# The experts' first product of an MoE layer as three products of high parts and rests

## The chip, the cores and the metric

The kernel runs on one core of a Trainium2 chip. Its time is device microseconds of one execution, and the median of several executions is given. The engines are PE (matrix products, with its own weight loads, PEld), DVE (VectorE), ACT (ScalarE), POOL (GpSimd, which here issues the indirect DMAs) and SP (which issues plain DMAs).

## What is computed

A graph network over 12500 nodes with 256 channels is followed by a mixture of experts. The change touches only the experts:

```python
x = x + _L0_gnn_ref(_layernorm(x, axis=-1), edge_index, edge_weight, ...)
x = x + _L0_ffn_ref(_layernorm(x, axis=-1)[None], ...)[0]

# _L0_ffn_ref: E = 8 experts, K = 2 of them per token, D = 256, H = 512
xn = (x - mu) * jax.lax.rsqrt(var + EPS) * gamma + beta
logits = jnp.einsum('bsd,de->bse', xn, Wr) + br
top_vals, top_idx = jax.lax.top_k(logits, K)
w = jax.nn.softmax(top_vals, axis=-1)
for e in range(E):
    h = jax.nn.gelu(jnp.einsum('bsd,dh->bsh', xn, W1[e]) + b1[e], approximate=False)
    y_e = jnp.einsum('bsh,hd->bsd', h, W2[e]) + b2[e]
    y = y + y_e * w_full[..., e, None]
```

Each token goes to two of eight experts, so there are 25000 pairs of token and expert (a few more with padding). All data are fp32.

## The kernel before

The stages up to the routing (two rounds of message sums, norms, the router) are the same in both kernels and take the first 4.4 ms. They leave a table in DRAM that lists, expert after expert, the rows of the tokens with their weights. `run_experts` then works through FFN_TILES = 105 tiles of TILE = 256 rows. Tiles of one expert follow each other. The loop has 13 rounds of 8 tiles, and the last tile is written out behind it.

The five engines each run a program of their own, written in a fixed order, and meet through counters (semaphores). In the step of tile s they do this:

- SP waits until scatters of the expert before have landed where a new expert begins (L1789 to L1791), counts `s_turn` up (L1792), and loads the table of tile s+6.
- POOL waits for `s_turn` and for each half of `result`, and scatters tile s with addition into `out`, in two indirect DMAs of 128 rows (L1824). Then it gathers the rows of tile s+5 in two indirect DMAs (L1807). Four tiles of rows are held.
- PE transposes the rows of tile s+2 (L1850), makes the first product of tile s+1 (L1865) and the second of tile s (L1878).
- ACT scales the transposed rows of tile s+2 into `xT` (L1910), applies Gelu to tile s+1 in PSUM (L1918), and multiplies `yb` of tile s by the router's weights into `result` (L1926).
- DVE copies the expert's W1 of tile s+2 into `w1_tile` (L1954), splits the hidden values of tile s+1 into `hT_high` and `hT_low` (L1964 and L1966, two halves), and adds b2 to the second product of tile s, into `yb` (L1974).

The first product is 8 matmuls of fp32 operands, 128 x 128 by 128 x 256. The second is already three products of parts in the format fp32r: high by high, high by rest, rest by high, which makes 24 matmuls of 256 columns. The parts of W2 were made once, in the stage before: ACT makes the high part of each expert's W2 (L1421, L1424), and DVE subtracts it (L1679). POOL then still scatters routing entries (L1508).

Most tiles are double-buffered over s (the index q or k % 2). PE's wait for a buffer of `ps_1` is `s_hT_low` of two tiles before, that of ACT for `result` is the landing of the scatter of tile s-2.

Of the kernel before, what the change touches and what calls it, by code (L numbers as in the profile page):

```python
# [1729 lines left out]
def run_experts(nc, d, t):  # L1730
# [3 lines left out]
    with phase(nc, "ffn") as (sb, ps, sem, ctx):  # L1734
# [6 lines left out]
        w1_tile = sb("w1_tile", [P, 2, CG * HIDDEN], F32)  # L1741
# [12 lines left out]
        s_w1_tile = sem("s_w1_tile")  # L1754
# [86 lines left out]
        def _(pe):  # L1841
# [15 lines left out]
            def first_product(s, q):  # L1857
                pe.wait_ge(s_xT, s * CG + CG)
                pe.wait_ge(s_w1_tile, s + 1)

                if not isinstance(s, int) or s > 1:
                    pe.wait_ge(s_hT_low, s * 2)
                for hg in range(HG):
                    for g in range(CG):
                        last = pe.matmul(ps_1[:, q, hg, :],  # L1865
                                         w1_tile[:, q, g * HIDDEN + hg * P:g * HIDDEN + (hg + 1) * P],
                                         xT[:, q, g * TILE:(g + 1) * TILE], start=(g == 0), stop=(g == CG - 1))
                    if hg % 2 == 1:
                        last.then_inc(s_one, 1)
# [29 lines left out]
        def _(act):  # L1899
# [3 lines left out]
            def scale_rows(s, q):  # L1903
# [5 lines left out]
                for g in range(CG):  # L1909
                    act.activation(xT[:, q, g * TILE:(g + 1) * TILE], ps_x[:, q, g * TILE:(g + 1) * TILE], ACT.Identity, bias=t["beta"][:, g:g + 1],  # L1910
                                   scale=t["gamma"][:, g:g + 1]).then_inc(s_xT, 1)

# [15 lines left out]

            scale_rows(0, 0)
            scale_rows(1, 1)  # L1930
            activate(0, 0)

            def tile(i, s, k):
                if not isinstance(s, int):
                    scale_rows(s + 2, k % 2)
                    activate(s + 1, (k + 1) % 2)
                weigh(i, s, k)
# [4 lines left out]
        def _(dve):  # L1942
# [14 lines left out]
            def split_hidden(s, q):  # L1957
                for half in range(2):
                    a, b = half * 2, half * 2 + 2
                    dve.wait_ge(s_hidden, s * HG + b)  # L1960

                    if half == 0 and (not isinstance(s, int) or s > 1):
                        dve.wait_ge(s_two, s)
                    dve.tensor_copy(hT_high[:, q, a:b, :], ps_1[:, q, a:b, :]).then_inc(s_hT_high, 1)  # L1964
                    dve.wait_ge(s_hT_high, s * 2 + half + 1)
# [145 lines left out]
```

## Time and profile before

| | |
|---|---|
| median of 3 runs | 5158.47 us (5158.16 to 5162.58) |
| the profiled execution | 5151.87 us, its span 5150.2 us |
| granted TensorE clock, mean over the span | 0.766 |
| busy over the span | PE 74%, POOL 72%, PEld 66%, DVE 61%, ACT 16% |
| the experts' stage | from about 4413 us of the span to its end |

In the profile a row names the line, the engine, the operation, what it writes and what it reads. An idle time stands with what ended it, and "issue" there means that the engine waited for nothing that the profile shows. An fp32 matmul leaves two records for each instruction of the program, an fp32r matmul one. A PE record's duration contains the pipeline's latency, so the rate of matmuls is read from the starts of successive records and not from their durations. Averages over the whole span say little here, since the experts are its last seventh.

### The profile page before, as it was taken

What the parts mean: (1) busy time and instruction counts of PE and PEld (TensorE: products, weight loads), DVE (VectorE), ACT (ScalarE), POOL (GpSimd) and SP (SyncE); (2) the same over time, 40 slices, a digit from 0 to 9 for tenths busy, and PEclk for the clock granted to TensorE, in tenths of its full rate; (3) what the DMA queues carried; (4) which work ended last, traced back from release to release, by engine and by line L of the source; (5) the groups of instructions that cost most, each with busy time, mean ns of one, the idle gap of its engine ahead of it and who ended that gap; (6) DMA issues with size and microseconds to landing.
All of it is one profiled execution on the core that took longest, in us unless ns stands there. A gap on an engine that the chain in (4) does not pass through costs nothing. (4 is left out here: it accounts for less than half of the span.)

```text
span 5150.2 us, 124465 instructions
## 1 busy us (share of the span) xinstructions
PE 3819.5 (74%) x20040; PEld 3396.7 (66%) x20041; DVE 3117.1 (61%) x9213; ACT 818.4 (16%) x1832; POOL 3723.7 (72%) x3766
## 2 busy tenths in 40 slices
PE   8677777777777775777777777777777476699998
PEld 6566666666666664666666666666666366699998
DVE  6555555555555556655555555555555688566665
ACT  4000000000000001500000000000000365344444
POOL 3677777777777775677777777777777367677787
PEclk9777777777777776877777777777777655899999
DMA  6343333333333332344333333333333276345444
GB/s 215 114 110 109 109 109 109 109 109 109 109 110 109 109 109 84 111 110 110 109 109 110 109 109 109 109 109 109 109 109 109 73 201 155 53 77 79 78 78 75
DMA packets 318227, 559.35 MB, mean 109 GB/s; under 512 B 137057, under 2 KB 204033, under 8 KB 318018
## 3 DMA queue, kind: packets, MB, share of 16 engines
q0 software_dynamic: 190848, 449.23, 33.4%
q1 hardware_dynamic: 100098, 100.65, 7.4%
q10 hardware_dynamic: 27200, 8.60, 0.9%
q8 instruction: 26, 0.43, 0.0%
q14 instruction: 55, 0.45, 0.0%
HBM read 477.60 MB, written 80.47 MB: 108 GB/s over the span
## 5 line engine op out<-in xcount | busy, mean ns | idle before, releaser
L798 POOL DMA_INDIRECT c_messages<-h,c_indices x2996 | 2839.0, 948 | 930.6 <-issue 875.4
L845 PE MATMUL c_partial<-c_onehot,c_messages 128*128 128x128 f32 x12504 | 2545.3, 363 | 1056.7 <-DMA c_messages<-h,c_indices 535.6
L845 PEld LDWEIGHTS c_partial<-c_onehot,c_messages 128*128 128x128 f32 x12504 | 2202.8, 261 | 1390.7 <-DVE c_onehot L863 785.2
L896 DVE TENSOR_TENSOR sums<-sums,c_partial 128x256 f32 x3126 | 1315.8, 421 | 1551.3 <-PE c_partial L845 1459.0
L863 DVE TENSOR_SCALAR c_onehot<-iota,edge_dst,edge_w 128x128 f32<-128x128 f32 x3136 | 1137.5, 363 | 0.1
L784 ACT ACTIVATE sums<-c_z,columns 128x192 f32 x256 | 93.8, 417 | 3667.4 <-DVE z_stats L870 3444.7
L1824 POOL DMA_INDIRECT out<-ffn_result,ffn_table x210 | 335.8, 1599 | 89.2 <-issue 36.0
L1865 PE MATMUL ffn_ps<-ffn_xT,ffn_w_tile 128*128 128x256 f32 x1680 | 382.2, 381 | 0.0
L1865 PEld LDWEIGHTS ffn_ps<-ffn_xT,ffn_w_tile 128*128 128x128 f32 x1680 | 312.7, 191 | 38.6
L1807 POOL DMA_INDIRECT ffn_rows<-tokens,ffn_table x218 | 238.6, 1095 | 67.9 <-issue 62.5
L1508 POOL DMA_INDIRECT table<-rt_entry,rt_slot x196 | 188.1, 960 | 101.8 <-issue 55.9
L1878 PE MATMUL ffn_ps<-ffn_w_high,ffn_hT_high 128*128 x840 | 257.0, 306 | 0.0
L1964 DVE CAST ffn_hT_high<-ffn_ps 128x512 fp32r<-128x512 f32 x210 | 145.1, 691 | 178.3 <-ACT ffn_ps L1918 176.4
L1878 PE MATMUL ffn_ps<-ffn_w_high,ffn_hT_low 128*128 x840 | 237.1, 282 | 0.0
L1878 PE MATMUL ffn_ps<-ffn_w,ffn_hT_high 128*128 x840 | 237.0, 282 | 0.0
L824 PE MATMUL c_z<-sums,w 128*128 x1024 | 215.0, 359 | 0.0
L824 PEld LDWEIGHTS c_z<-sums,w 128*128 128x128 f32 x1024 | 195.7, 222 | 0.0
L1918 ACT ACTIVATE ffn_ps<-ffn_ps,ffn_b1T 128x256 f32<-128x256 f32 x420 | 169.8, 444 | 65.3 <-PE ffn_ps L1865 65.3
L1878 PEld LDWEIGHTS ffn_ps<-ffn_w_high,ffn_hT_high 128*128 128x128 f32 x840 | 160.2, 191 | 2.7
L1878 PEld LDWEIGHTS ffn_ps<-ffn_w,ffn_hT_high 128*128 128x128 f32 x840 | 160.2, 191 | 2.7
L1878 PEld LDWEIGHTS ffn_ps<-ffn_w_high,ffn_hT_low 128*128 128x128 f32 x840 | 160.2, 191 | 0.0
L1966 DVE TENSOR_TENSOR ffn_hT_low<-ffn_ps,ffn_hT_high 128x512 fp32r<-128x512 f32 x210 | 145.2, 691 | 7.2
(188 smaller groups left out, 2440.7 us busy)
## 6 DMA issues: line engine op xcount, KB each, us to landing
c_messages<-h SPq DMA_DIRECT2D x8320, 1.0 KB
c_messages<-h ACTq DMA_DIRECT2D x8320, 1.0 KB
c_messages<-h,c_indices POOLq DMA_INDIRECT x2996
x<-in_x SPq DMA_DIRECT2D x28, 896.0 KB, 4.7
h<-pi_h SPq DMA_DIRECT2D x14, 896.0 KB
out<-rt_x SPq DMA_DIRECT2D x14, 896.0 KB
tokens<-rt_tokens SPq DMA_DIRECT2D x14, 896.0 KB
h<-ph_h SPq DMA_DIRECT2D x24, 512.0 KB
```

The lines of the kernel that those rows point to most:

```text
L798: pool.indirect_dma_start(messages[:, k, :], None, source, bass.IndirectOffsetOnAxis(ap=indices[:, k:k + 1], axis=0)).then_inc(s_message[k ...
L824: last = pe.matmul(z[:, co, :], t["w2"][:, k, co * P:(co + 1) * P], sums[:, k, bass.ds(chunk * Z_COLS, Z_COLS)], start=(k == 0), stop=(k = ...
L845: last = pe.matmul(partial[:, k % TURN_BANKS, g * P:(g + 1) * P], messages[:, slot, g * P:(g + 1) * P], onehot[:, k % TURN_ONEHOTS, :], st ...
L863: return dve.tensor_scalar(onehot[:, slot, :], t["iota"][:], t["edge_dst"][:, bass.ds(step, 1)], t["edge_w"][:, bass.ds(step, 1)], ALU.is_ ...
L896: dve.tensor_tensor(where, where, partial[:, k % TURN_BANKS, 0:C].rearrange("p (g n) -> p g n", g=CG), ALU.add).then_inc(s_added, 1)
L1508: pool.indirect_dma_start(d["table"], bass.IndirectOffsetOnAxis(ap=slot[:, b, c, j:j + 1], axis=0), entry[:, b, c, j, :], None).then_inc(s ...
L1807: pool.indirect_dma_start(rows[:, row_slot, h, :], None, d["tokens"], bass.IndirectOffsetOnAxis(ap=table[:, k, h, 0:1], axis=0)).then_inc( ...
L1824: pool.indirect_dma_start(d["out"], bass.IndirectOffsetOnAxis(ap=table[:, k, h, 0:1], axis=0), result[:, k % 2, h, :], None, compute_op=AL ...
L1865: last = pe.matmul(ps_1[:, q, hg, :], w1_tile[:, q, g * HIDDEN + hg * P:g * HIDDEN + (hg + 1) * P], xT[:, q, g * TILE:(g + 1) * TILE], sta ...
L1878: last = pe.matmul(ps_2[:, q, h, :], rows_part[:, q, hg, h * P:(h + 1) * P], w_part[:, bass.ds(e * (HG * C) + hg * C, C)], start=(hg == 0 ...
L1918: act.activation(ps_1[:, q, hg, :], ps_1[:, q, hg, :], ACT.Gelu, bias=b1T[:, bass.ds(e * HG + hg, 1)]).then_inc(s_hidden, 1)
L1966: dve.tensor_tensor(hT_low[:, q, a:b, :], ps_1[:, q, a:b, :], hT_high[:, q, a:b, :].bitcast(F32), ALU.subtract).then_inc(s_hT_low, 1)
```

## The change

The first product is written like the second: three products of fp32r parts. `w1_tile` goes. Instead ACT makes `w1_high` from W1 and `xT_high` from `xT` by copies into fp32r, and DVE makes `w1_low` and `xT_low` by subtraction. The order of the programs changes with it: DVE's step of tile s is now `low_rows(s+2)`, the first half of `split_hidden(s+1)`, `bias_two(s)`, the second half of `split_hidden(s+1)`, and `low_weight(s+3)`. ACT's step has `high_weight(s+3)` between Gelu and the weighing.

```diff
             def first_product(s, q):
-                pe.wait_ge(s_xT, s * CG + CG)
-                pe.wait_ge(s_w1_tile, s + 1)
+                pe.wait_ge(s_xT_low, s + 1)
+                pe.wait_ge(s_w1_low, s + 1)
...
+                parts = ((w1_high, xT_high), (w1_high, xT_low), (w1_low, xT_high))
                 for hg in range(HG):
                     for g in range(CG):
-                        last = pe.matmul(ps_1[:, q, hg, :],
-                                         w1_tile[:, q, g * HIDDEN + hg * P:g * HIDDEN + (hg + 1) * P],
-                                         xT[:, q, g * TILE:(g + 1) * TILE], start=(g == 0), stop=(g == CG - 1))
+                        for n, (w_part, x_part) in enumerate(parts):
+                            last = pe.matmul(ps_1[:, q, hg, :],
+                                             w_part[:, q, g * HIDDEN + hg * P:g * HIDDEN + (hg + 1) * P],
+                                             x_part[:, q, g * TILE:(g + 1) * TILE],
+                                             start=(g == 0 and n == 0), stop=(g == CG - 1 and n == 2))
...
+                act.wait_ge(s_xT, s * CG + CG)
+                act.activation(xT_high[:, q, :], xT[:, q, :], ACT.Copy).then_inc(s_xT_high, 1)
+
+            def high_weight(s, q):
+                e = act.value_load(t["tile_expert"][0:1, bass.ds(s, 1)], min_val=0, max_val=E - 1)
+
+                if not isinstance(s, int) or s > 1:
+                    act.wait_ge(s_one, s * 2 - 2)
+                act.activation(w1_high[:, q, :], w1[:, bass.ds(e * (CG * HIDDEN), CG * HIDDEN)], ACT.Copy
+                               ).then_inc(s_w1_high, 1)
...
                     scale_rows(s + 2, k % 2)
                     activate(s + 1, (k + 1) % 2)
+                    high_weight(s + 3, (k + 1) % 2)
                 weigh(i, s, k)
...
-            def take_weight(s, q):
+            def low_weight(s, q):
                 e = expert_of(s)
...
-                if not isinstance(s, int) or s > 1:
-                    dve.wait_ge(s_one, s * 2 - 2)
-                dve.tensor_copy(w1_tile[:, q, :], w1[:, bass.ds(e * (CG * HIDDEN), CG * HIDDEN)]
-                                ).then_inc(s_w1_tile, 1)
...
+                dve.wait_ge(s_w1_high, s + 1)
+                dve.tensor_tensor(w1_low[:, q, :], w1[:, bass.ds(e * (CG * HIDDEN), CG * HIDDEN)],
+                                  w1_high[:, q, :].bitcast(F32), ALU.subtract).then_inc(s_w1_low, 1)
+
+            def low_rows(s, q):
+
+                dve.wait_ge(s_xT_high, s + 1)
+                dve.tensor_tensor(xT_low[:, q, :], xT[:, q, :], xT_high[:, q, :].bitcast(F32),
+                                  ALU.subtract).then_inc(s_xT_low, 1)
...
             def tile(i, s, k):
                 if not isinstance(s, int):
-                    take_weight(s + 2, k % 2)
-                    split_hidden(s + 1, (k + 1) % 2)
+                    low_rows(s + 2, k % 2)
+                    split_hidden(s + 1, (k + 1) % 2, 0)
                 bias_two(s, k % 2)
+                if not isinstance(s, int):
+                    split_hidden(s + 1, (k + 1) % 2, 1)
+                    low_weight(s + 3, (k + 1) % 2)
```

In DVE's program, one step of the loop (a tile in the middle of a round) reads as follows before, where `ffn_w_8846` is the held W1 of all experts. Rows of register work are left out.

```order
L1954 COPY ffn_w_tile<-ffn_w_8846 128x1024
...
L1964 CAST ffn_hT_high<-ffn_ps 128x512
...
L1966 TENSOR_TENSOR ffn_hT_low<-ffn_ps,ffn_hT_high 128x512
...
L1964 CAST ffn_hT_high<-ffn_ps 128x512
...
L1966 TENSOR_TENSOR ffn_hT_low<-ffn_ps,ffn_hT_high 128x512
...
L1974 TENSOR_TENSOR ffn_yb<-ffn_ps,ffn_b 128x512
```

The same step of DVE in the changed kernel:

```order
L1982 TENSOR_TENSOR ffn_xT_low<-ffn_xT,ffn_xT_high 128x512
...
L1991 CAST ffn_hT_high<-ffn_ps 128x512
...
L1993 TENSOR_TENSOR ffn_hT_low<-ffn_ps,ffn_hT_high 128x512
...
L2001 TENSOR_TENSOR ffn_yb<-ffn_ps,ffn_b 128x512
...
L1991 CAST ffn_hT_high<-ffn_ps 128x512
...
L1993 TENSOR_TENSOR ffn_hT_low<-ffn_ps,ffn_hT_high 128x512
...
L1976 TENSOR_TENSOR ffn_w_low<-ffn_w_8846,ffn_w_high 128x1024
```

The copy has gone, two subtractions with both inputs in SBUF have come, and the second half of the split stands behind the addition of b2.

In ACT's program, the changed step of a tile, from the weighing of the tile before on:

```order
L1945 ACTIVATE ffn_result<-ffn_yb,ffn_table 128x256 x2
...
L1919 ACTIVATE ffn_xT<-ffn_ps_x,beta,gamma 128x256 x2
...
L1922 ACTIVATE ffn_xT_high<-ffn_xT 128x512
...
L1937 ACTIVATE ffn_ps<-ffn_ps,ffn_b1T 128x256
...
L1929 ACTIVATE ffn_w_high<-ffn_w_8846 128x1024
```

Between L1919 and the four Gelus of L1937 stands one new ACTIVATE, and behind them the other, ahead of the next weighing. POOL's and SP's programs are the same but for their line numbers.

## Rows read from the trace of the kernel before

**Rows 1.** Windows: length; busy PE, PEld, DVE, ACT, POOL; TensorE clock; DMA share, GB/s.

```profile
4500.00:5100.00 600.00, 600.00 (x3905) 563.24 (x3904) 366.31 (x533) 295.49 (x710) 479.54 (x356) 1.00 0.50 78
```

**Rows 2.** Timeline of PE over one tile: start us, us, operation.

```profile
4514.56 0.60 PE L1850 MATMUL ffn_ps_x<-ident,ffn_rows 128*128 128x128 f32 x4
4515.00 3.62 PE L1865 MATMUL ffn_ps<-ffn_xT,ffn_w_tile 128*128 128x256 f32 x16
...
4518.57 0.28 PE L1878 MATMUL ffn_ps<-ffn_w,ffn_hT_high 128*128 x1
...
4521.32 0.60 PE L1850 MATMUL ffn_ps_x<-ident,ffn_rows 128*128 128x128 f32 x4
```

**Rows 3.** Timeline of POOL, three tiles around the start of a new expert.

```profile
4530.55 1.62 POOL L1824 DMA_INDIRECT out<-ffn_result,ffn_table  x1 [0.40 <-ACT ffn_result L1926]
...
4537.95 1.61 POOL L1824 DMA_INDIRECT out<-ffn_result,ffn_table  x1 [1.29 <-SPq L1792]
...
4541.74 1.01 POOL L1807 DMA_INDIRECT ffn_rows<-tokens,ffn_table  x1 [0.30 <-issue]
4543.06 0.98 POOL L1807 DMA_INDIRECT ffn_rows<-tokens,ffn_table  x1 [0.30 <-issue]
4544.35 1.63 POOL L1824 DMA_INDIRECT out<-ffn_result,ffn_table  x1 [0.30 <-issue]
...
4550.79 1.62 POOL L1824 DMA_INDIRECT out<-ffn_result,ffn_table  x1 [0.30 <-issue]
```

**Rows 4.** Timeline of POOL and DVE where a gather and DVE's copy overlap.

```profile
4624.21 1.50 POOL L1807 DMA_INDIRECT ffn_rows<-tokens,ffn_table  x1 [0.30 <-issue]
...
4624.16 0.69 DVE L1954 COPY ffn_w_tile<-ffn_w 128x1024 f32 x1 [0.44 <-issue]
```

**Rows 5.** Groups of the loop's steps, 4436.0 to 5125.4 us: busy us, mean ns, idle before.

```profile
L1824 POOL DMA_INDIRECT out<-ffn_result,ffn_table x204 | 326.2, 1599 | 85.9 <-issue 34.5 <-ACT ffn_result L1926 32.5 <-SPq L1792 18.8
L1807 POOL DMA_INDIRECT ffn_rows<-tokens,ffn_table x204 | 225.1, 1103 | 62.2 <-issue 58.5 <-ACT ffn_result L1926 3.7
```

**Rows 6.** Timeline of POOL: first scatter of tile 0 and of tile 102.

```profile
4436.03 1.63 POOL L1824 DMA_INDIRECT out<-ffn_result,ffn_table  x1 [10.29 <-ACT ffn_result L1926]
...
5125.45 1.62 POOL L1824 DMA_INDIRECT out<-ffn_result,ffn_table  x1 [0.42 <-ACT ffn_result L1926]
```

**Rows 7.** Timeline in the stage before: W2's parts beside POOL's scatters.

```profile
4382.45 0.96 POOL L1508 DMA_INDIRECT table<-rt_entry,rt_slot  x1 [0.30 <-issue]
4382.52 1.04 ACT L1421 ACTIVATE ffn_w_high<-ffn_w 128x1024 fp32r<-128x1024 f32 x1
...
4384.51 1.22 DVE L1679 TENSOR_TENSOR ffn_w<-ffn_w,rt_ps_y 128x1024 fp32r<-128x1024 f32 x1 [0.67 <-ACT rt_ps_y L1424]
4384.97 0.96 POOL L1508 DMA_INDIRECT table<-rt_entry,rt_slot  x1 [0.30 <-issue]
```

**Rows 8.** Timeline of DVE and ACT in the tile of rows 2.

```profile
4514.87 0.69 DVE L1974 TENSOR_TENSOR ffn_yb<-ffn_ps,ffn_b 128x512 f32<-128x512 f32 x1 [0.61 <-PE ffn_ps L1878]
4515.82 0.69 DVE L1954 COPY ffn_w_tile<-ffn_w 128x1024 f32 x1 [0.26 <-issue]
4518.23 0.69 DVE L1964 CAST ffn_hT_high<-ffn_ps 128x512 fp32r<-128x512 f32 x1 [1.72 <-ACT ffn_ps L1918]
4518.96 0.69 DVE L1966 TENSOR_TENSOR ffn_hT_low<-ffn_ps,ffn_hT_high 128x512 fp32r<-128x512 f32 x1
...
4515.68 0.91 ACT L1926 ACTIVATE ffn_result<-ffn_yb,ffn_table 128x256 f32<-128x256 f32 x2 [2.87 <-DVE ffn_yb L1974]
4516.49 1.00 ACT L1910 ACTIVATE ffn_xT<-ffn_ps_x,beta,gamma 128x256 f32<-128x256 f32 x2
4517.39 0.81 ACT L1918 ACTIVATE ffn_ps<-ffn_ps,ffn_b1T 128x256 f32<-128x256 f32 x2
```

**Rows 9.** Timeline: the stage's second gather, and PE's first use of its rows.

```profile
4414.76 0.97 POOL L1807 DMA_INDIRECT ffn_rows<-tokens,ffn_table  x1 [0.31 <-issue]
...
4417.60 0.69 PE L1850 MATMUL ffn_ps_x<-ident,ffn_rows 128*128 128x128 f32 x2 [43.87 <-DMA ffn_rows<-tokens,ffn_table]
```

More of the change, by code:

```diff
@@ L1740, in run_experts @@
         xT = sb("xT", [P, 2, CG * TILE], F32)
-        w1_tile = sb("w1_tile", [P, 2, CG * HIDDEN], F32)
+        xT_high = sb("xT_high", [P, 2, CG * TILE], F32R)
+        xT_low = sb("xT_low", [P, 2, CG * TILE], F32R)
+        w1_high = sb("w1_high", [P, 2, CG * HIDDEN], F32R)
+        w1_low = sb("w1_low", [P, 2, CG * HIDDEN], F32R)
         hT_high = sb("hT_high", [P, 2, HG, TILE], F32R)
@@ L1753, in run_experts @@
         s_xT = sem("s_xT")
-        s_w1_tile = sem("s_w1_tile")
+        s_xT_high = sem("s_xT_high")
+        s_xT_low = sem("s_xT_low")
+        s_w1_high = sem("s_w1_high")
+        s_w1_low = sem("s_w1_low")
         s_one = sem("s_one")
@@ L1927, in weigh @@
                                    scale=table[:, k, h, 1:2].bitcast(F32)).then_inc(s_result, 1)
+            high_weight(0, 0)
             scale_rows(0, 0)
+            high_weight(1, 1)
             scale_rows(1, 1)
             activate(0, 0)
+            high_weight(2, 0)
             def tile(i, s, k):
@@ L1947, in expert_of, with split_hidden @@
                 return dve.value_load(t["tile_expert"][0:1, bass.ds(s, 1)], min_val=0, max_val=E - 1)
-            def take_weight(s, q):
+            def low_weight(s, q):
                 e = expert_of(s)
-                if not isinstance(s, int) or s > 1:
-                    dve.wait_ge(s_one, s * 2 - 2)
-                dve.tensor_copy(w1_tile[:, q, :], w1[:, bass.ds(e * (CG * HIDDEN), CG * HIDDEN)]
-                                ).then_inc(s_w1_tile, 1)
[L1957 to L1965, printed above, removed]
-                    dve.tensor_tensor(hT_low[:, q, a:b, :], ps_1[:, q, a:b, :], hT_high[:, q, a:b, :].bitcast(F32),
-                                      ALU.subtract).then_inc(s_hT_low, 1)
+                dve.wait_ge(s_w1_high, s + 1)
[5 more added lines that the diff above has]
+                                  ALU.subtract).then_inc(s_xT_low, 1)
+            def split_hidden(s, q, half):
+                a, b = half * 2, half * 2 + 2
+                dve.wait_ge(s_hidden, s * HG + b)
+                if half == 0 and (not isinstance(s, int) or s > 1):
+                    dve.wait_ge(s_two, s)
+                dve.tensor_copy(hT_high[:, q, a:b, :], ps_1[:, q, a:b, :]).then_inc(s_hT_high, 1)
+                dve.wait_ge(s_hT_high, s * 2 + half + 1)
+                dve.tensor_tensor(hT_low[:, q, a:b, :], ps_1[:, q, a:b, :], hT_high[:, q, a:b, :].bitcast(F32),
+                                  ALU.subtract).then_inc(s_hT_low, 1)
             def bias_two(s, q):
```

10 lines of the change are left out of this document (7 added, 3 removed).

## The prediction

> **What bounds the kernel now.** I read the busy times of the experts' stage first. Over 600 us PE is busy all the time at a granted clock of 1.00, the 2.4 GHz level, while DVE has 61%, ACT 49% and POOL 80% [rows 1]. So PE sets the pace. The whole-span shares hide this, since the change touches only the last seventh of the span.
>
> Next I read one tile of PE as starts, not durations. From transposes to transposes it takes 4521.32 - 4514.56 = 6.76 us [rows 2]. The four transposes take 4515.00 - 4514.56 = 0.44 us. The second product's last 23 matmuls run from 4518.57 to 4521.32, 0.1196 us each. What is left for the first product's 16 records is 4518.57 - 4515.00 less one fp32r matmul, 3.45 us: 0.43 us for each of the 8 fp32 matmuls, as much as 3.6 fp32r ones.
>
> Then I asked which engine is next, and there the share misleads. An indirect DMA on POOL is followed by 0.30 us that the profile calls issue, whatever is waiting. POOL's busy 80% is therefore nearly a full engine. In rows 3 POOL falls behind, because at tile 15 a new expert starts and it has to wait 1.29 us for SP's turn. After that it works without a free moment, and its own pace can be read: 4544.35 - 4537.95 = 6.40 us and 4550.79 - 4544.35 = 6.44 us for a tile. The reader is to see that every idle time there is 0.30. I take 6.42 us as POOL's cycle when nothing lengthens its DMAs.
>
> In the whole stage the second gather of a tile is longer than that. All gathers are 1103 ns in the mean [rows 5] where an undisturbed pair is 1.01 and 0.98 [rows 3]. The longest, 1.50 us, lies beside DVE's copy of W1 [rows 4]. The excess is 204 x 1.103 - 204 x 0.995 = 22 us over 102 tiles, 0.22 us a tile, so POOL's cycle with the copy is 6.42 + 0.22 = 6.64 us, just inside PE's 6.76.
>
> **The change, part by part.** PE: the 8 fp32 matmuls go (3.45 us), and 24 fp32r matmuls of the same 128 x 128 by 128 x 256 come at 0.1196, 2.87 us. PE's tile becomes 0.44 + 48 x 0.1196 = 6.18 us, 0.58 us less. The price is that of L1878, where the moving and the held operand have the same sizes, so I see no reason for another.
>
> DVE: the copy of 1024 elements goes (0.69 us). `low_weight` is the operation of L1679, 1024 elements with both inputs in SBUF: 1.22 us [rows 7]. `low_rows` has 512; every DVE operation on 512 here takes 0.69 [rows 8]. DVE's tile is then 1.22 + 6 x 0.69 = 5.36 us. To it come a hand-over of 0.04 for each of some six waits on its own or others' results (4518.96 - 4518.23 - 0.69), and 0.26 for the register work ahead of `low_weight`, as ahead of the copy [rows 8]: about 5.9 us.
>
> ACT: `high_weight` is 1.04 us, as L1421 [rows 7]. `xT_high` has 512 elements, between the 0.51 of 256 (L1926's pair takes 0.91, overlapped) and 1.04; I take 0.7. From the weighing to the end of the first two Gelus ACT takes 4517.39 + 0.81 - 4515.68 = 2.5 us, and two more Gelus take 0.8 [rows 8]. With 1.75 of new work and 0.3 of waits that is some 5.4 us.
>
> The order of the waits, with T the start of the transposes. `yb` of the tile before starts at T + 0.31 and ends at T + 1.0; `result` starts at T + 1.12 and `xT` at T + 1.93 (4514.87, 4515.68 and 4516.49 less 4514.56). `xT_high` can run from T + 3.0 to 3.7. DVE meanwhile makes the second half of the split (to T + 2.5) and `low_weight` (to T + 4.0), then `low_rows` (to 4.7), and the first half of the next split (to 6.2). The next `yb` is due at T + 6.18 + 0.31 = 6.5. So the half moved behind `bias_two` is done at T + 2.5, while PE needs it only at T + 0.44 + 2.87 = 3.3. Each of these waits is covered, by 0.3 us at the narrowest (DVE ahead of `yb`). If that cover were gone, DVE's 5.9 plus what it lost would be the tile.
>
> POOL: none of its instructions changes, but the copy that lengthened gathers is gone. Its cycle is 6.42 us. That is more than PE's 6.18, DVE's 5.9 and ACT's 5.4: POOL becomes the bound. PE will wait for gathered rows instead. I looked for a loop through both that could be longer. From the end of a gather its rows land within 4417.60 - 4414.76 - 0.97 = 1.9 us [rows 9]; the tile two before it leaves PE 6.2 us later, its scatter starts 2.5 us after that, and 6.1 us later the gather three tiles on has ended. That is 16.7 us for three tiles, 5.6 a tile, so nothing but POOL's own work binds.
>
> **Does a subtraction hold up POOL as the copy does?** This decides the sign. The rows say no. At 4384.51 DVE begins a subtraction of 1024 with both inputs in SBUF, at 4384.97 a POOL scatter begins inside it with 0.76 us still to run, and it takes 0.96 us like one beside nothing [rows 7]. It is one of eight scatters that began during L1679, and the others are alike. Neither did L1679 grow. I take zero, and as the other end a lengthening in proportion to the copy's: 0.22 x (1.22 + 0.69) / 0.69 = 0.61 us a tile. The Trainium skill (page "SBUF — State Buffer", section "SBUF: two separate sides") says that VectorE and GpSimd share a pair of ports, which a VectorE copy of fp32 within SBUF takes for its whole duration, and so does an instruction with two SBUF inputs, against a GpSimd operation that reads SBUF. On the copy the trace agrees (1.50 beside 0.98). By the second half the subtractions would delay each indirect DMA that begins inside them, and the result would be rival B; rows 7 show no such delay.
>
> **The sum.** The steps from the first scatter of tile 0 to that of tile 102 last 5125.45 - 4436.03 = 689.4 us [rows 6]. Six of these 102 cycles hold a start of an expert where POOL waits over a microsecond, 1.29 the first of them; that cycle, with an undisturbed gather, is 4537.95 - 4530.55 = 7.40 [rows 3]. It stays, since it waits for a landing counted from POOL's own scatter. After the change: 96 x 6.42 + 6 x 7.40 = 660.7 us. The gain is 28.7 us. Ahead of it the first tile has two more operations on its path (`xT_high` and `low_rows`, 0.7 each) and a shorter first product (0.6): under 1 us. The last two tiles wait for landings as before. The profiled execution would go from 5151.87 to 5123.2; it lies 6.6 us below the median of the runs shown, and I take the difference over to it: 5158.5 - 28.7 = 5129.8 us.
>
> **The rivals.** What a measurement can tell from no change here is about 0.2%, 10 us, the bounds being 5148 and 5169.
>
> A (the forecast): POOL binds at 6.42. It gives 5130, with 5123 to 5137 for a cycle of 6.35 (both gathers at 0.98) to 6.49 (as much above). Chance 0.66.
>
> B, the other side: the two subtractions delay POOL's DMAs by 0.61 us a tile. The cycle is 7.03, the steps last 102 x 7.03 + 6 = 723 us, the time is 5192. It turns into slower once they cost more than 6.76 - 6.48 = 0.28 us a tile plus 0.1 for the threshold; at 0.3 to 0.4 it is 5160 to 5170. For it speaks that the copy did this; against it rows 7. Chance 0.10, of which 0.08 slower.
>
> C: the chain ACT, DVE, PE does not close in 6.42. The order is tight: `low_rows` needs `xT_high`, the next split needs `low_rows`, `yb` stands behind it, and the other half behind `yb`. Were each of the seven hand-overs 0.1 instead of 0.04 and `xT_high` late by 0.3, DVE's tile would be 6.6: 5158.5 - 102 x (6.76 - 6.6) = 5142. At 6.7 it is 5152, no change. Chance 0.14, a third of it within 0.2%.
>
> D: POOL isn't the bound either, because its 0.30 shrinks when work is queued, and PE's 6.18 shows. That is 102 x 0.58 = 59 us, 5099. Against it: in rows 3 work was queued, and the idle time stayed 0.30. Chance 0.05.
>
> E: the change doesn't buy PE anything: fp32r matmuls of this operand order run slower than L1878's, at 0.144 or more. It gives 5158. Against it stands that both shapes are equal. Chance 0.05.
>
> **How the numbers follow.** The time is A's, 5130. Faster is A, D, two thirds of C and a little of B: 0.66 + 0.05 + 0.10 + 0.01 = 0.82. Within 0.2%: E, a third of C, a tenth of B: 0.10. Slower: 0.08. The range runs from A's lower end, a little below, to C's upper part: 5117 to 5150. It leaves out D, B and a part of E and C, about 0.2.
>
> **What would show it.** In the profile after, a window of the stage has POOL's indirect DMAs with 0.30 us ahead of nearly all of them, gathers at 1.01 and 0.98, and PE below 100% (6.18 / 6.45 = 96%) with its waits at L1856 for the gathered rows. PE's fp32r matmuls start 0.12 us apart in both products. L1976 takes 1.22 and L1982 0.69. If gathers or scatters are longer beside L1976, it is B; if PE waits for `s_xT_low` or `s_hT_low`, it is C. Wrong would be, above all, an idle time on POOL other than 0.30, or landings so late that PE's loop over three tiles passes 19.3 us.

## The result and the profile after

The changed kernel takes 5190.52 us (median of 4, 5187.19 to 5192.95), beside 5160.39 us for the kernel before in the same rounds. The ratio is 1.0058, 95% interval 1.0044 to 1.0073: slower by some 30 us, where 28.7 us faster had been forecast. The profiled execution took 5187.19 us, its span is 5185.5 us.

The window of the stage that answers to [rows 1] (length; busy PE, PEld, DVE, ACT, POOL; clock; DMA share, GB/s):

```profile
4500.00:5100.00 600.00, 540.89 (x4396) 524.27 (x4395) 438.12 (x592) 428.24 (x844) 494.28 (x339) 1.00 0.48 74
```

PE is no longer full (600 then, 541 now), at the same granted clock of 1.00, and POOL has risen from 479.5 to 494.3 with fewer instructions. The first row of PE's waits (engine, line, what is waited for; total us, times, longest) says for what PE stands still, gathered rows:

```profile
PE ffn_ps_x L1856 <- DMA ffn_rows<-tokens,ffn_table: 59.1, 84, 1.7
```

That is 84 times in a window of some 85 tiles, so the bound has moved to POOL as forecast. But POOL's groups (busy us, mean ns, idle before) show another POOL than the forecast's:

```profile
L1830 POOL DMA_INDIRECT out<-ffn_result,ffn_table x170 | 271.8, 1599 | 54.5 <-issue 52.0 <-SPq L1798 2.2 <-PE ffn_ps_x L1856 0.3
L1813 POOL DMA_INDIRECT ffn_rows<-tokens,ffn_table x169 | 223.1, 1320 | 51.5 <-issue 50.9 <-SPq L1798 0.3 <-ACT ffn_result L1945 0.3
```

Scatters are unchanged at 1599 ns. Gathers are 1320 ns, more than the 1103 of before [rows 5], where 995 had been forecast. Nearly every idle time is "issue". The timeline of POOL over a part of one tile:

```profile
4607.29 1.62 POOL L1830 DMA_INDIRECT out<-ffn_result,ffn_table  x1 [0.30 <-issue]
...
4611.11 1.73 POOL L1813 DMA_INDIRECT ffn_rows<-tokens,ffn_table  x1 [0.30 <-issue]
```

And that of DVE in this tile and the one before:

```profile
4603.58 1.22 DVE L1976 TENSOR_TENSOR ffn_w_low<-ffn_w,ffn_w_high 128x1024 fp32r<-128x1024 f32 x1 [0.23 <-issue]
4604.72 0.69 DVE L1982 TENSOR_TENSOR ffn_xT_low<-ffn_xT,ffn_xT_high 128x512 fp32r<-128x512 f32 x1
...
4610.72 1.23 DVE L1976 TENSOR_TENSOR ffn_w_low<-ffn_w,ffn_w_high 128x1024 fp32r<-128x1024 f32 x1 [0.23 <-issue]
```

The first gather of the tile begins at 4611.11, inside the subtraction that runs from 4610.72 to 4611.95 and has 0.84 us to go. It takes 1.73, which is 0.72 more than the 1.01 of a gather beside nothing. The gather of the tile before began at 4604.07, 0.73 before the end of `low_weight`, and took 1.62, 0.61 more. So the subtraction that was priced at nothing costs POOL, the bound, more than half a microsecond in each of these two tiles. This is rival B's mechanism.

Over the stage, from the first scatter of tile 0 to that of tile 102, in POOL's timeline:

```profile
4438.35 1.63 POOL L1830 DMA_INDIRECT out<-ffn_result,ffn_table  x1 [8.06 <-ACT ffn_result L1945]
...
5160.95 1.62 POOL L1830 DMA_INDIRECT out<-ffn_result,ffn_table  x1 [0.30 <-issue]
```

These 102 steps last 722.6 us, 7.08 a tile. The sum had 660.7 and rival B 723. Before, they were 689.4 [rows 6].

Each DMA_INDIRECT of the stage in this trace can be compared with the DVE operations at its side. 101 gathers began inside `low_weight`. It had 0.777 us to go in the mean, and they took 0.641 us longer than 1.01 or 0.98: what is left, less 0.136. (The 101 leave out one gather that began 0.01 us after the start of `low_weight`, at 5079.64. It was not longer, and neither was one at 4450.77 that began 0.04 us after it; for every other one of the loop the difference is 0.12 to 0.14.) 65 DMAs began before a `low_weight` that then started beside them, and took 0.007 us longer, at most 0.03. This is the theory that the experiments had to test: **an indirect DMA that begins inside a DVE instruction with two SBUF inputs ends later by what is left of that instruction, less some 0.13 us. One that has begun already is not touched.** The rivals to it were the longer chain through ACT and DVE (C) and DVE's own load.

### The profile page after: what moved, and what is told of

The parts are those of the page before. It is cut to its first block and busy times, and to the rows that moved or that the text cites. A ratio compares the mean times of both kernels' runs of the same rounds, so it can differ in the third digit from the quotient of the medians.

```text
span 5185.5 us, 126988 instructions
## 1 busy us (share of the span) xinstructions
PE 3776.3 (73%) x20880; PEld 3381.9 (65%) x20881; DVE 3234.0 (62%) x9320; ACT 1003.0 (19%) x2045; POOL 3768.4 (73%) x3766
## 5 line engine op out<-in xcount | busy, mean ns | idle before, releaser
L1813 POOL DMA_INDIRECT ffn_rows<-tokens,ffn_table x218 | 282.6, 1297 | 68.0 <-issue 64.6
L1873 PE MATMUL ffn_ps<-ffn_xT_high,ffn_w_high 128*128 128x256 f32 x840 | 246.8, 294 | 0.0
L1887 PE MATMUL ffn_ps<-ffn_w_high,ffn_hT_high 128*128 x840 | 238.3, 284 | 2.3 <-DVE ffn_hT_low L1993 2.3
L1873 PE MATMUL ffn_ps<-ffn_xT_high,ffn_w_low 128*128 128x256 f32 x840 | 238.3, 284 | 0.0
L1873 PE MATMUL ffn_ps<-ffn_xT_low,ffn_w_high 128*128 128x256 f32 x840 | 238.0, 283 | 0.0
L1937 ACT ACTIVATE ffn_ps<-ffn_ps,ffn_b1T 128x256 f32<-128x256 f32 x420 | 166.5, 446 | 32.1 <-issue 14.4
L1873 PEld LDWEIGHTS ffn_ps<-ffn_xT_high,ffn_w_high 128*128 128x128 f32 x840 | 161.5, 192 | 0.4 <-DVE ffn_xT_low L1982 0.4
```

The costliest lines, as they stand in the source:

```text
L1813: pool.indirect_dma_start(rows[:, row_slot, h, :], None, d["tokens"], bass.IndirectOffsetOnAxis(ap=table[:, k, h, 0:1], axis=0)).then_inc( ...
L1873: last = pe.matmul(ps_1[:, q, hg, :], w_part[:, q, g * HIDDEN + hg * P:g * HIDDEN + (hg + 1) * P], x_part[:, q, g * TILE:(g + 1) * TILE], ...
L1887: last = pe.matmul(ps_2[:, q, h, :], rows_part[:, q, hg, h * P:(h + 1) * P], w_part[:, bass.ds(e * (HG * C) + hg * C, C)], start=(hg == 0 ...
L1937: act.activation(ps_1[:, q, hg, :], ps_1[:, q, hg, :], ACT.Gelu, bias=b1T[:, bass.ds(e * HG + hg, 1)]).then_inc(s_hidden, 1)
```

## The experiments

In the table "gathers" is the mean of the row that answers to L1813 in 4500:5100. It comes from the one profiled execution, whose span is in the last column, and the executions of one kernel can differ: in rows_input_psum the profiled one was the fastest by far. Ratios are to the kernel before in the same rounds.

| kernel | median us (runs) | ratio, interval | gathers ns | its profiled span |
|---|---|---|---|---|
| changed | 5190.52 (4) | 1.0058, 1.0044 to 1.0073 | 1320 | 5185.5 |
| second_input_psum | 5130.92 (4) | 0.9945, 0.9928 to 0.9962 | 997 | 5127.7 |
| weight_input_psum | 5139.60 (5) | 0.9961, 0.9946 to 0.9975 | 1034 | 5140.6 |
| early_low | 5199.94 (4) | 1.0075, 1.0058 to 1.0092 | 1330 | 5199.4 |
| before_add | 5165.46 (10) | 1.0011, 1.0001 to 1.0020 | 1149 | 5167.6 |
| four_pieces | 5141.49 (6) | 0.9967, 0.9954 to 0.9979 | 1098 | 5145.6 |
| rows_input_psum | 5187.91 (5) | 1.0060, 1.0043 to 1.0076 | 1031 | 5132.6 |
| rows_input_psum_again | 5179.77 (6) | 1.0043, 1.0027 to 1.0059 | 1051 | 5143.1 |
| two_of_three | 5155.09 (10) | 0.9992, 0.9983 to 1.0002 | 1116 | 5154.7 |
| parts_once | 5142.07 (8) | 0.9969, 0.9959 to 0.9980 | 1011 | 5139.3 |
| rows_first | 5164.97 (8) | 1.0023, 1.0013 to 1.0033 | 997 | 5160.7 |
| pieces_and_psum | 5134.73 (5) | 0.9957, 0.9944 to 0.9970 | 1039 | 5132.1 |

### The second input in PSUM

```diff
-                    act.activation(xT[:, q, g * TILE:(g + 1) * TILE], ps_x[:, q, g * TILE:(g + 1) * TILE], ACT.Identity, bias=t["beta"][:, g:g + 1],
+                    act.activation(ps_x[:, q, g * TILE:(g + 1) * TILE], ps_x[:, q, g * TILE:(g + 1) * TILE], ACT.Identity, bias=t["beta"][:, g:g + 1],
...
-                act.activation(xT_high[:, q, :], xT[:, q, :], ACT.Copy).then_inc(s_xT_high, 1)
+                act.activation(xT_high[:, q, :], ps_x[:, q, :], ACT.Copy).then_inc(s_xT_high, 1)
...
+                second, op = w1_high[:, q, :].bitcast(F32), ALU.subtract
+                if not isinstance(s, int):
+                    second, op = ps_1[:, q, :, :].rearrange("p a b -> p (a b)"), ALU.min
                 dve.tensor_tensor(w1_low[:, q, :], w1[:, bass.ds(e * (CG * HIDDEN), CG * HIDDEN)],
-                                  w1_high[:, q, :].bitcast(F32), ALU.subtract).then_inc(s_w1_low, 1)
+                                  second, op).then_inc(s_w1_low, 1)
...
-                dve.tensor_tensor(xT_low[:, q, :], xT[:, q, :], xT_high[:, q, :].bitcast(F32),
+                dve.tensor_tensor(xT_low[:, q, :], ps_x[:, q, :], xT_high[:, q, :].bitcast(F32),
                                   ALU.subtract).then_inc(s_xT_low, 1)
```

The rows' subtraction reads the scaled rows in PSUM, where ACT now leaves them. The weight's subtraction is replaced in the loop by a minimum with a PSUM operand of the same size, so the low part of W1 is not computed there. PE's wait ahead of the transposes goes by `s_xT_low`, since the rows now stay in PSUM until then. The number, size and order of instructions stay.

> The changed kernel with no two-SBUF VectorE instruction left in the loop: low_rows subtracts from the scaled rows in PSUM, and in the loop low_weight takes its second input from a free PSUM buffer (a minimum instead of a difference, so W1's rests are other numbers). Counts, sizes and order are kept. Theory (an indirect DMA that begins inside a VectorE instruction with both inputs in SBUF waits for its end): gathers fall from 1.32 us in the mean to 1.00, POOL's cycle from 7.08 to 6.42, the time from 5190 to about 5125 to 5135. Rival (the chain ACT, VectorE, TensorE in its new order is what lasts 7.1): no change, 5190.

Measured: 5130.92 us. The stage's window and POOL's gathers:

```profile
4500.00:5100.00 600.00, 590.73 (x4820) 574.88 (x4820) 479.89 (x650) 455.12 (x928) 480.72 (x370) 1.00 0.52 81
```

```profile
L1812 POOL DMA_INDIRECT ffn_rows<-tokens,ffn_table x184 | 183.5, 997 | 56.1 <-issue 50.6 <-ACT ffn_result L1944 4.0 <-SPq L1797 1.5
```

Gathers are 997 ns where 995 was forecast, scatters 1599 as before, and PE is busy for 98%. This is not a matter of another place in time: from the first scatter on, 59 gathers and 6 scatters begin inside the minimum, which takes the same 1.22 us, and none is longer by more than 0.01 us. POOL's timeline from one tile's first scatter to the next one's:

```profile
4603.48 1.61 POOL L1829 DMA_INDIRECT out<-ffn_result,ffn_table  x1 [0.30 <-issue]
...
4609.88 1.62 POOL L1829 DMA_INDIRECT out<-ffn_result,ffn_table  x1 [0.30 <-issue]
```

The tile takes 6.40 us. The 102 steps last 660.9 us here (5103.00 - 4442.13), where the sum of the prediction had 660.7. What has changed is the memory in which one input lies (and, for the weight, the arithmetic done on it), so the whole 60 us between the two kernels hang on that. The chain through ACT and DVE, with as many instructions as in the changed kernel, closes within 6.42 us: rival C falls, and so does DVE's load.

### Only the weight's input in PSUM

The edit of `low_weight` in the diff above alone; the low part of W1 is not computed in the loop.

> The changed kernel, in which low_weight alone takes its second input from PSUM (a minimum instead of a difference, so W1's rests are other numbers); low_rows still has two inputs in SBUF. Theory: only an indirect DMA that begins inside low_rows (0.69 us) still waits, a mean of at most 0.1 to 0.25 us a tile; the time is 5130 to 5150. If both subtractions counted in proportion to their length, a third of the loss would stay: 5150. Rival (chain): 5190.

Measured: 5139.6 us, gathers at 1034 ns. `low_weight` alone carries 51 of the 60 us. The rows' subtraction, with two SBUF inputs still, leaves 37 ns a gather.

This trace also shows how sharp the rule's edge is. Two second gathers that begin just behind the start of the rows' subtraction (POOL's timeline, then DVE's):

```profile
4681.68 0.98 POOL L1813 DMA_INDIRECT ffn_rows<-tokens,ffn_table  x1 [0.30 <-issue]
...
4688.12 1.49 POOL L1813 DMA_INDIRECT ffn_rows<-tokens,ffn_table  x1 [0.30 <-issue]
```

```profile
4681.66 0.74 DVE L1985 TENSOR_TENSOR ffn_xT_low<-ffn_xT,ffn_xT_high 128x512 fp32r<-128x512 f32 x1
...
4688.07 0.68 DVE L1985 TENSOR_TENSOR ffn_xT_low<-ffn_xT,ffn_xT_high 128x512 fp32r<-128x512 f32 x1
```

The one that begins 0.02 us behind it takes its usual time, and it is the subtraction that is longer. The one that begins 0.05 us behind it pays 0.51 us, and the subtraction nothing. All 30 such gathers divide so: 18 that begin up to 0.037 us behind pay at most 0.01 us, and the subtraction is 0.04 to 0.07 us longer, while 12 that begin 0.049 to 0.069 us behind pay 0.48 to 0.51 us. So it goes both ways, but what DVE can lose is small.

### The weight's subtraction one place earlier

```diff
+                    low_weight(s + 3, (k + 1) % 2)
                 bias_two(s, k % 2)
                 if not isinstance(s, int):
                     split_hidden(s + 1, (k + 1) % 2, 1)
-                    low_weight(s + 3, (k + 1) % 2)
```

> The changed kernel with one line moved: low_weight(s+3) stands ahead of bias_two(s) and not behind the second half of the split. Same work, full result. Theory: what counts is only whether an indirect DMA begins inside the subtraction. Ahead of bias_two it starts while VectorE waits for TensorE, at about the start of the first scatter; inside the 1.9 us between two starts it would cost nothing, and if it covers the start of a scatter it costs up to 1.1. I expect the gathers at 1.0 and the time at 5130 to 5165. Rival (lengthening in proportion to overlap): no change, since the overlap stays.

Measured: 5199.94 us, gathers at 1330 ns. The expectation was wrong, and the rows say why. A first gather in POOL's timeline, and the subtraction beside it in DVE's:

```profile
4606.13 1.77 POOL L1813 DMA_INDIRECT ffn_rows<-tokens,ffn_table  x1 [0.30 <-issue]
```

```profile
4605.79 1.22 DVE L1976 TENSOR_TENSOR ffn_w_low<-ffn_w,ffn_w_high 128x1024 fp32r<-128x1024 f32 x1 [0.40 <-ACT ffn_w_high L1929]
```

The place in the order did not move it in time. The subtraction now waits for ACT's high part, and begins at the same point of POOL's cycle as before, 0.34 us ahead of the first gather. Of 94 such gathers the lengthening was what is left less 0.119 (standard deviation 0.019), so the rule holds while my idea of where the instruction would land didn't.

### The kernel before with an addition in place of the copy

```diff
-                dve.tensor_copy(w1_tile[:, q, :], w1[:, bass.ds(e * (CG * HIDDEN), CG * HIDDEN)]
-                                ).then_inc(s_w1_tile, 1)
+                dve.tensor_tensor(w1_tile[:, q, :], w1[:, bass.ds(e * (CG * HIDDEN), CG * HIDDEN)], nothing[:],
+                                  ALU.add).then_inc(s_w1_tile, 1)
```

`nothing` is a tile of zeros in SBUF. The first product stays in fp32.

> The kernel before, in which the copy of W1's part (0.69 us) is written as an addition of zeros in SBUF (1.22 us, two SBUF inputs). TensorE's programme is unchanged. Theory: a DMA that begins inside it is lengthened by what is left of it less 0.13, up to 1.1 us; POOL's cycle goes from 6.64 to 6.42 + 0 to 0.9, so if a start falls inside, to 7.0 and the time to 5185; if none does, 5160 stays. Rival (the loss belongs to the new order of the chain): 5160.

Measured: 5165.46 us, ratio 1.0011 with an interval of 1.0001 to 1.0020, which is within what counts as no change. The two-input operation lengthens single DMAs here too, by up to 1 us (gathers in the mean 1149 ns), but the fp32 product hides most of it: PE is busy for 599.35 of the 600 us. By its time alone the run decides nothing, since the theory had named 5185 if a start fell inside the addition and 5160 if none did. By its rows it does: the 69 DMAs of the loop that began 0.05 us or more inside the addition, with over 0.13 us of it left, were longer by what was left less 0.127 (0.12 to 0.14).

### The subtraction in four pieces

```diff
-                dve.tensor_tensor(w1_low[:, q, :], w1[:, bass.ds(e * (CG * HIDDEN), CG * HIDDEN)],
-                                  w1_high[:, q, :].bitcast(F32), ALU.subtract).then_inc(s_w1_low, 1)
+                for j in range(4):
+                    cut = slice(j * (CG * HIDDEN // 4), (j + 1) * (CG * HIDDEN // 4))
+                    dve.tensor_tensor(w1_low[:, q, cut], w1[:, bass.ds(e * (CG * HIDDEN) + j * (CG * HIDDEN // 4), CG * HIDDEN // 4)],
+                                      w1_high[:, q, cut].bitcast(F32), ALU.subtract).then_inc(s_w1_low, 1)
```

PE waits for four counts a tile in place of one. Nothing is left out.

> The changed kernel with the weight's subtraction (1.22 us, two SBUF inputs) issued as four instructions of 256 elements each, same work and result. Theory: a DMA_INDIRECT that begins inside a VectorE instruction with two SBUF inputs ends later by what is left of that one instruction, less some 0.13 us. A piece lasts some 0.3 us, so at most 0.2 us is lost at a start: first gathers of a tile near 1.0 to 1.2 us in place of 1.6, POOL's cycle 6.45 to 6.65, time 5130 to 5145 us. Rival 1, the queue of descriptors waits until VectorE has a gap between such instructions, not for one of them: pieces that stand back to back act as one, gathers stay at 1.6, time 5190 us. Rival 2, VectorE's own order is what costs (its 5.9 us a tile becomes 6.1): 5190 us or more.

Measured: 5141.49 us, gathers at 1098 ns. A gather in POOL's timeline that begins inside the first piece, and the pieces in DVE's (one row for the four that stand back to back):

```profile
4868.20 1.21 POOL L1813 DMA_INDIRECT ffn_rows<-tokens,ffn_table  x1 [0.30 <-issue]
```

```profile
4868.10 1.43 DVE L1978 TENSOR_TENSOR ffn_w_low<-ffn_w,ffn_w_high 128x256 fp32r<-128x256 f32 x4 [0.23 <-issue]
```

One piece takes 0.42 us in the trace. At 4868.20 there are 0.32 left of the first piece and 1.33 of all four. The gather is 0.20 longer, so what counts is the one instruction and not the run of them. The same work costs POOL a third of what it did, though DVE has more to do. Part of the rest is the rows' subtraction, uncut, which now stands across the start of 48 second gathers and makes them 0.22 us longer in the mean.

### Only the rows' input in PSUM, twice

The first and third edits of the first diff, with the weight's subtraction as in the changed kernel. Nothing is left out.

> The changed kernel with the rows' subtraction alone reading its full-precision input in PSUM (ScalarE scales the turned rows in place there); the weight's subtraction stays as it is. Theory (only a DMA that begins inside such an instruction pays): the rows' subtraction stood across no start of a DMA in nearly all tiles of the changed kernel, so taking it away gives nothing: gathers stay at a mean near 1.32 us, time 5180 to 5195 us. Rival (every instruction with two SBUF inputs costs in proportion to its length): 0.69 of 1.91 us goes, a third of the loss, time near 5170 us.

Measured: four executions took 5187.7 to 5192.8 us, as the theory has it, and one took 5134.3. It is the profiled one. In it the weight's subtraction begins just behind the first gather's start (POOL's timeline, then DVE's):

```profile
4606.16 1.01 POOL L1812 DMA_INDIRECT ffn_rows<-tokens,ffn_table  x1 [0.30 <-issue]
```

```profile
4606.23 1.23 DVE L1975 TENSOR_TENSOR ffn_w_low<-ffn_w,ffn_w_high 128x1024 fp32r<-128x1024 f32 x1 [0.23 <-issue]
```

It starts 0.07 us after the gather and costs nothing, with both inputs in SBUF and 1.22 us long. So I ran the same kernel again.

> The kernel of rows_input_psum unchanged, in more executions. There one execution of five took 5134.3 us (its trace has the weight's subtraction beginning 0.07 us after the first gather's start, gathers mean 1.03 us) and four took 5188 to 5193 us. Theory (what counts is whether the gather begins inside the subtraction, and the tile's loop settles in one phase or the other): again two clusters near 5134 and 5188 us with nothing between but executions that change over on the way. Rival (something outside the kernel made one execution short): all executions near 5188 us, and the kernel before in the same rounds spreads as widely.

Measured: 5144.82, 5163.39, 5171.62, 5187.92, 5188.19 and 5191.10 us, while the kernel before stayed within 5154.13 to 5161.66. They are spread between 5134 and 5191 and not in two clusters. That the ones in between changed over on their way is shown for one of them: the trace of the 5144.82 one has both cycles. From POOL's timeline late in the stage, gathers before and after it changes, and from DVE's the subtraction beside the last of them:

```profile
5010.39 1.01 POOL L1812 DMA_INDIRECT ffn_rows<-tokens,ffn_table  x1 [0.30 <-issue]
...
5016.78 1.01 POOL L1812 DMA_INDIRECT ffn_rows<-tokens,ffn_table  x1 [0.30 <-issue]
5018.10 1.12 POOL L1812 DMA_INDIRECT ffn_rows<-tokens,ffn_table  x1 [0.30 <-issue]
...
5087.20 1.56 POOL L1812 DMA_INDIRECT ffn_rows<-tokens,ffn_table  x1 [0.30 <-issue]
...
5094.17 1.68 POOL L1812 DMA_INDIRECT ffn_rows<-tokens,ffn_table  x1 [0.31 <-issue]
```

```profile
5093.74 1.22 DVE L1975 TENSOR_TENSOR ffn_w_low<-ffn_w,ffn_w_high 128x1024 fp32r<-128x1024 f32 x1 [0.23 <-issue]
```

The tile takes 5016.78 - 5010.39 = 6.39 us in one phase and 5094.17 - 5087.20 = 6.97 in the other, in one execution of one program. That what counts is how DVE's instruction stands to the start of the DMA is shown by this more plainly than by any edit.

### Two of the first product's three products

```diff
-                parts = ((w1_high, xT_high), (w1_high, xT_low), (w1_low, xT_high))
+                parts = ((w1_high, xT_high), (w1_high, xT_low))
```

The product of W1's low part by the rows' high part is left out.

> The changed kernel with the third of the first product's three products (low part of the weight by high part of the rows) left out; all parts are still made. TensorE has 16 matmuls of 0.12 us less in a tile, 1.9 us of some 6.2 in this stage. Theory (POOL's four DMAs and the delayed start bind, TensorE waits): no change, 5180 to 5195 us, TensorE waits for rows in nearly every tile. Rival (the chain from a gather through TensorE, ScalarE and VectorE back to the scatter sets the cycle): the chain is shorter by up to 1.9 us a tile, the time falls well below, to 5130 us or less.

The expectation speaks of 16 matmuls; the edit takes out 8, 0.96 us a tile. Measured: 5155.09 us, so neither of the two. PE waits for rows 88 times in the window, 109.7 us in all, and POOL's idle times are mostly "issue" (96.1 of 113.6 us), so POOL is the bound as in the changed kernel. But its gathers are 1116 ns. DVE's step has moved ahead by some tenths, and where `low_weight` falls beside the second scatter it costs nothing (99 such, 0.006 us in the mean). 53 DMAs of the loop still begin inside a subtraction and pay 0.48 us in the mean, 26 us in all, which with the 660.9 of second_input_psum comes near the 684.1 us that the 102 steps last here. PE's shorter work paid only by way of this phase.

### The parts of W1 made once

```diff
+            for e in range(E):
+                full = w1[:, e * EXPERT_WORDS:(e + 1) * EXPERT_WORDS]
+                dve.wait_ge(s_high_all, e + 1)
+                dve.tensor_tensor(full.bitcast(F32R), full,
+                                  high_all[:, e * EXPERT_WORDS:(e + 1) * EXPERT_WORDS].bitcast(F32),
+                                  ALU.subtract).then_inc(s_low_all, 1)
...
-                dve.tensor_tensor(w1_low[:, q, :], w1[:, bass.ds(e * (CG * HIDDEN), CG * HIDDEN)],
-                                  w1_high[:, q, :].bitcast(F32), ALU.subtract).then_inc(s_w1_low, 1)
+                dve.tensor_copy(w1_low[:, q, :], low_all[:, bass.ds(e * (CG * HIDDEN), CG * HIDDEN)]
+                                ).then_inc(s_w1_low, 1)
```

With it the rows' input is in PSUM, ACT copies the high part in each tile, and `yb` and `result` lie in the memory of another tile, `x`. Nothing is left out.

> As rows_input_psum, and the weight's high and low parts of all experts are made once at the stage's start; in each tile ScalarE copies the high part and VectorE copies the low part (one SBUF input, 0.69 us, the same instruction as in the kernel before). Theory: a copy delays a DMA that begins inside it by no more than it did before (first gathers 1.0 to 1.5 us), but it can also stand across a gather's end: POOL's cycle 6.45 to 6.7, and the stage's start is dearer by some 5 to 10 us for the parts of eight experts: 5135 to 5160 us. Rival (VectorE's number of instructions or the tile's longer chain is the cost, not the inputs): 5185 us or more.

Measured: 5142.07 us, gathers at 1011 ns. The first scatter of the stage begins at 4447.86, later by 9.5 us than in the changed kernel and by 5.7 than in second_input_psum, which is half of what it has above 5131. The gathers are only 14 ns longer than in second_input_psum, and the scatters, at 1608 ns, 9.

### The weight's subtraction behind the rows'

```diff
                     low_rows(s + 2, k % 2)
+                    low_weight(s + 2, k % 2)
                     split_hidden(s + 1, (k + 1) % 2, 0)
                 bias_two(s, k % 2)
                 if not isinstance(s, int):
                     split_hidden(s + 1, (k + 1) % 2, 1)
-                    low_weight(s + 3, (k + 1) % 2)
```

This is on top of the rows' input in PSUM. Nothing is left out.

> rows_input_psum with the weight's subtraction issued behind the rows' one of the same tile (for tile s+2 in place of s+3 and one place later in VectorE's order); same work and result. In the changed kernel's trace the rows' parts are ready 0.65 us after the first gather's start, so the weight's subtraction would begin some 1.3 us after it: near the second gather's start, on either side of it. Theory: where it begins after that start it costs nothing and the cycle is 6.42 (5131 us); where before, the second gather is lengthened by up to 1.1 us in place of the first (5190 to 5230 us); the trace shows which, and in both no first gather is long. Rival (VectorE's load as such costs): no change from 5188 us.

Measured: 5164.97 us. Gathers are at 997 ns, undisturbed, and now a scatter is long (POOL's timeline, then DVE's):

```profile
4585.37 1.89 POOL L1829 DMA_INDIRECT out<-ffn_result,ffn_table  x1 [0.30 <-issue]
```

```profile
4584.59 1.23 DVE L1975 TENSOR_TENSOR ffn_w_low<-ffn_w,ffn_w_high 128x1024 fp32r<-128x1024 f32 x1 [0.17 <-issue]
```

It has 0.45 left at 4585.37 and the scatter is 0.32 longer than 1.57. The loss has changed places as the rule has it, but to the scatters and not to the second gather as I had expected, and scatters are 1757 ns in the mean in place of 1599. 204 of them by 0.158 are 32 us, which from 5131 makes 5163.

### Pieces and PSUM together

four_pieces and rows_input_psum in one kernel, nothing left out.

> four_pieces and rows_input_psum together, nothing left out. four_pieces lost time in its trace at two places: pieces of the weight (0.05 us at a first gather's start) and the rows' subtraction, uncut, at the second gather's start (0.16 us). Theory: the second goes, gathers come to a mean of 1.0 to 1.05 us, POOL's cycle to 6.45 to 6.55, time 5128 to 5140 us, in all executions alike (no long two-input instruction is left, so no phase is dear). Rival (the pieces' cost is VectorE's own added time, 0.2 us a tile): no better than four_pieces, 5141 us or more.

Measured: 5134.73 us (5133.83 to 5138.50), ratio 0.9957, gathers at 1039 ns, all executions close together. This version beats both kernels: it keeps the three products and takes away nearly all of the delay.

## Why the prediction was wrong

**What bounds the kernel, and what comes next.** Right. PE bound before; after the change POOL does, with 0.30 us ahead of nearly every DMA, and PE waits at L1856 for rows.

**PE's price.** Right. From PE's timeline of the changed kernel, successive matmuls of the first product:

```profile
4609.81 0.28 PE L1873 MATMUL ffn_ps<-ffn_xT_high,ffn_w_high 128*128 128x256 f32 x1
4609.92 0.28 PE L1873 MATMUL ffn_ps<-ffn_xT_low,ffn_w_high 128*128 128x256 f32 x1
4610.04 0.28 PE L1873 MATMUL ffn_ps<-ffn_xT_high,ffn_w_low 128*128 128x256 f32 x1
```

They start 0.12 apart, so rival E falls. Rival D falls too: POOL's 0.30 did not shrink, in any run.

**DVE and ACT.** Right in size: L1976 takes 1.22 and L1982 0.69. The chain of waits that C feared closes in 6.42 (second_input_psum).

**POOL's cycle of 6.42 when nothing lengthens its DMAs, and the sum of 660.7 us.** Right, but for a kernel in which nothing does. second_input_psum has 660.9 us and 5130.92, against the forecast's 5129.8. That the two times agree within 1.1 us is partly luck, since two terms cancel. In its profiled execution the stage's first gather begins at 4420.74, 7.3 us later than the 4413.45 of the kernel before, which the forecast didn't have and which was not explained. And the forecast had added 6.6 us from the profiled execution to the median, where it is 1.5 here (5130.92 - 5129.38).

**The step that failed: "Does a subtraction hold up POOL as the copy does? The rows say no."** I took zero on the strength of L1679 in [rows 7], "a subtraction of 1024 with both inputs in SBUF". That instruction has one input in SBUF only. The row itself says `ffn_w<-ffn_w,rt_ps_y`: its second input is named `rt_ps_y`, and `high_again` in L1679 is a view of `ps_y`, a PSUM tile. So the row was evidence on another kind of instruction. It agrees with second_input_psum, where an operation of this form costs nothing, and says nothing about `low_weight`.

The trace of before did hold the right kind, some microseconds further on, in small. In the same stage L1697 reads two SBUF tiles (timeline of the kernel before, POOL's and then DVE's):

```profile
4390.02 1.06 POOL L1508 DMA_INDIRECT table<-rt_entry,rt_slot  x1 [0.30 <-issue]
```

```profile
4389.97 0.28 DVE L1697 TENSOR_TENSOR rt_within<-rt_within,rt_entered 128x113 f32<-128x113 f32 x1
```

The scatter begins with 0.23 us of L1697 left and is 0.10 longer than the 0.96 of [rows 7]. This is the only one of the three scatters inside L1697 that had more than 0.03 us of it left, and it would have turned the evidence round. The sentence that I had weighed against it was sound: the Trainium skill (page "SBUF — State Buffer", section "SBUF: two separate sides") counts instructions with two SBUF inputs among those that keep GpSimd off the shared ports for their whole duration, against a GpSimd operation that reads SBUF. The runs agree with it, and narrow it: the delay falls on a DMA that begins inside the instruction, 0.05 us or more behind its start, and not on one that has begun.

**The size of rival B.** It was set by the copy's proportion at 0.61 us a tile, 5192 us. Measured are 722.6 - 660.9 = 61.7 us over 102 steps, 0.60 a tile, and 5190.52. That the size fits is luck, since the proportion isn't the rule. The loss depends on where the instruction stands: from nothing (4606.23 above) to a microsecond nearly (a first gather of 2.03 us at 5058.73 in the changed kernel) for the same 1.22 us. Nor did the rows' subtraction bring its share in the changed kernel, as rows_input_psum shows with four executions near 5188.

The copy was a poor measure for another reason too, which the trace of before shows. A gather and the copy beside it (POOL's timeline, then DVE's):

```profile
4501.78 1.33 POOL L1807 DMA_INDIRECT ffn_rows<-tokens,ffn_table  x1 [0.30 <-issue]
...
4502.30 0.69 DVE L1954 COPY ffn_w_tile<-ffn_w 128x1024 f32 x1 [0.25 <-issue]
```

Here the gather has begun 0.52 us before the copy, and is 0.35 longer all the same. It ends 0.12 us after the copy does. Of the 102 second gathers of the steps 87 began before the copy, and they carry 17 of the 22 us of excess that the prediction read from [rows 5], 62 of them being longer. So the copy, which has one SBUF input, also holds up a gather that has begun, and the subtraction doesn't. The 15 that began inside the copy follow the subtraction's rule.

**The chances.** The range left out B, with 0.10. What the prediction knew then (a copy that does lengthen gathers, no other row of a two-input operation looked at) would have carried more.

**What stays open.** Why the loop settles in the one phase or the other was not found. In rows_input_psum_again the change came by a second gather of 1.12 us, but it has not been shown that this is the cause. The sharp edge of 0.04 to 0.05 us (weight_input_psum) means that hundredths of a microsecond decide over half a microsecond or more, but how that makes a phase hold was not followed. Nor was it tried why 0.13 us of the rest are free, or why a copy acts on a gather that has begun.

## What to carry to other kernels

Before a row is taken as evidence for a kind of instruction, read in the row itself, and then in the code, which memory each operand lies in. An alias in a source line hides it, the name behind the arrow doesn't. When POOL is the bound or next to it, look at DVE's instructions with two SBUF inputs that stand across a start of an indirect DMA: give one of the inputs PSUM, or cut the instruction in pieces, before moving it in the order, since the loop settles anew and a moved instruction may land on the next DMA.

## What the runs showed of the hardware

- An indirect DMA of 128 rows that begins inside a DVE instruction with two SBUF inputs, 0.05 us or more behind its start, is longer by what is left of it, less 0.12 to 0.14 us (101 gathers in the changed kernel, 94 in early_low). One that began before it is longer by 0.002 to 0.007 us in the mean, 0.04 at most.
- The edge is sharp: of 30 gathers in weight_input_psum that began within 0.07 us behind the start of a subtraction of 0.68 us, 18 at 0.037 us or less paid nothing and made the subtraction 0.04 to 0.07 us longer, and 12 at 0.049 us or more paid 0.48 to 0.51 us and left it as it was.
- A copy of 0.69 us with one SBUF input lengthens gathers that have begun as well (87 in the kernel before, 0.20 us in the mean).
- With one input in PSUM the same instruction costs such DMAs nothing (65 that began inside it in second_input_psum, at most 0.01 us longer).
- Four instructions back to back don't act as one: a DMA gets in at the end of the one that it met (0.20 longer with 0.32 of a piece and 1.33 of all left).
- One program on one core can take 5134 or 5191 us by the phase in which its engines fall into step, and can change over in the middle of an execution, at a granted clock of 1.00 in both cycles (rows_input_psum_again).
